# A deeper ring of buffers for the weight cast of a fused state-space and feed-forward kernel

### What is the reference?

```python
xn = _layernorm(x, axis=-1)                       # x: 16 x 2048 x 1024, float32
# attention part
xB = jnp.einsum('bsd,nd->bsn', xn, B)             # 128 states
state = jnp.tanh(state @ A.T + xb_t)              # 2048 steps, one after the other
out = jnp.einsum('bsn,dn->bsd', states, C) + D * xn
attn = _layernorm(out + xn) * gamma + beta
# feed-forward part (ternary weights, 1024 -> 4096 -> 4096 -> 4096 -> 1024)
h = silu(_tlin(xn, w1_w, w1_s)) * _tlin(xn, w2_w, w2_s)
h = gelu(_tlin(h, h1_w, h1_s))
h = gelu(_tlin(h, h2_w, h2_s))
return x + attn + _tlin(h, w3_w, w3_s)
```

### Which lines change?

The two load slots in `cin` become four slots in a new buffer `cinr`, with a semaphore each; loads are issued up to three units ahead of the unit being cast; `cout` grows from two slots to four, and a cast waits for the store of the unit four before instead of all stores up to the unit two before.

```diff
-        cout = sb1("cout", [128, 2 * 1024], BF16)
+        cinr = sb1("cinr", [128, 4 * 1024], F32)
+        cout = sb1("cout", [128, 4 * 1024], BF16)
...
+        clsems = (cl, clB, clC, clD)
+        L4N = {}
+        S2N = {}
+        lcur = [0]
+
         def emit_cast(nunits):
-            for _ in range(nunits):
+            target = min(cast_idx[0] + nunits, NCU)
+            while cast_idx[0] < target:
                 u = cast_idx[0]
-                if u >= NCU:
-                    return
                 cast_idx[0] += 1
-                src, dst = cast_units[u]
-                slot = u % 2
-                if u < 2:
-                    wait("sync", cv0, CV0_CONSTS)
-                wait("sync", cv, u - 1)
-                c2 = cin[:, slot * 1024:(slot + 1) * 1024]
-                clx = cl if slot == 0 else clB
-                ldn = dop("sync", lambda e, s=src, d=c2: e.dma_start(d, s), clx)
-                wait("vector", clx, ldn)
-                a_, b_ = csn(u - 2)
-                wait("vector", cs, a_)
-                wait("vector", csB, b_)
+                while lcur[0] < min(u + 4, NCU):
+                    v = lcur[0]
+                    lcur[0] += 1
+                    sl = v % 4
+                    wait("sync", cv, v - 3)
+                    L4N[v] = dop("sync", lambda e, s=cast_units[v][0],
+                                 d=cinr[:, sl * 1024:(sl + 1) * 1024]: e.dma_start(d, s),
+                                 clsems[sl])
+                slot = u % 4
+                wait("vector", clsems[slot], L4N[u])
+                if u >= 4:
+                    wait("vector", cs if (u - 4) % 2 == 0 else csB, S2N[u - 4])
                 cn = op("vector", lambda e, sl=slot: e.tensor_copy(
                     cout[:, sl * 1024:(sl + 1) * 1024],
-                    cin[:, sl * 1024:(sl + 1) * 1024]), cv)
+                    cinr[:, sl * 1024:(sl + 1) * 1024]), cv)
                 wait("sync", cv, cn)
-                dop("sync", lambda e, d=dst, sl=slot: e.dma_start(
+                S2N[u] = dop("sync", lambda e, d=cast_units[u][1], sl=slot: e.dma_start(
                     d, cout[:, sl * 1024:(sl + 1) * 1024]), cs if u % 2 == 0 else csB)
```

More of the change, by code:

```diff
@@ L133, in _build @@
                  "v1", "mmT", "v2", "mmB", "xb", "ac", "smm",
-                 "cl", "clB", "cv", "cs", "csB", "x2", "mmC", "v5g", "v5",
+                 "cl", "clB", "clC", "clD", "cv", "cs", "csB", "x2", "mmC", "v5g", "v5",
                  "sc2", "v5b", "wl", "wlB", "wh", "mmL", "scL", "vL",
@@ L139, in _build @@
         (cld, cv0, cmm, x0, v0, sc0, v0b, x1, v1, mmT, v2, mmB, xb, ac,
-         smm, cl, clB, cv, cs, csB, x2, mmC, v5g, v5, sc2, v5b, wl, wlB, wh,
-         mmL, scL, vL, mmH, scH, mmW, vW, mmC2, vC2, mmT3, v3, x3, x4,
-         mmF, v7, vout, sout, sdbg) = (SM[n] for n in names)
+         smm, cl, clB, clC, clD, cv, cs, csB, x2, mmC, v5g, v5, sc2, v5b,
+         wl, wlB, wh, mmL, scL, vL, mmH, scH, mmW, vW, mmC2, vC2, mmT3,
+         v3, x3, x4, mmF, v7, vout, sout, sdbg) = (SM[n] for n in names)
         sbT = lambda n, shp, dt: es.enter_context(nc.sbuf_tensor(n, shp, dt))
@@ L482, in _build @@
             cld, cv0, cmm, x0, v0, sc0, v0b, x1, v1, mmT, v2, mmB, xb,
-            ac, smm, cl, clB, cv, cs, csB, x2, mmC, v5g, v5, sc2, v5b)]
+            ac, smm, cl, clB, clC, clD, cv, cs, csB, x2, mmC, v5g, v5,
+            sc2, v5b)]
         for eng in ("sync", "vector", "scalar", "gpsimd", "tensor"):
```

### What did one profiled run look like?

The page is one execution under the profiler, slowest core; times in us unless marked ns, Lnnn a source line. Parts: engine busy times, 40 slices in busy tenths (PEclk is TensorE's granted clock), DMA queues, the critical chain, the costliest instruction groups (busy, mean ns, idle before and its releaser), DMA issues.

```text
span 8453.5 us, 83380 instructions; the slowest of 8 cores (8392.6 to 8453.5 us)
## 1 busy us (share of the span) xinstructions
PE 5866.0 (69%) x27786; PEld 2808.0 (33%) x27786; DVE 1572.7 (19%) x2510; ACT 1449.9 (17%) x4870; POOL 105.4 (1%) x196
## 2 busy tenths in 40 slices
PE   0443332323224996999599699869969977996996
PEld 0332211212112443444244244434424433442443
DVE  2312121212124002300500320140032014004101
ACT  0064444434320100100010011011001001100100
POOL 0000000000000000000000000000000000000000
PEclk9999999999999997999799799989979988997998
DMA  3334555555554443444344344334434433443443
GB/s 100 93 107 146 136 136 133 134 136 132 134 135 118 145 154 110 140 150 149 102 150 151 107 142 150 139 115 149 153 106 142 153 130 120 151 153 102 147 150 112
DMA packets 288304, 1122.41 MB, mean 133 GB/s; under 512 B 32532, under 2 KB 33813, under 8 KB 214168
## 3 DMA queue, kind: packets, MB, share of 16 engines
q1 hardware_dynamic: 260248, 1016.40, 37.7%
q0 software_dynamic: 27648, 100.68, 3.8%
HBM read 1007.90 MB, written 109.05 MB: 132 GB/s over the span
## 4 chain that ended last, share of the span: by engine, by line
PE 57%; DVE 5%; DMA 4%; issue 2%; ACT 0%; SPq 0%; POOL 0%; DVEq 0%; POOLq 0%; ACTq 0%
PE pE L633 42%; PE pA L571 5%; PE pB L576 4%; PE pG L662 3%; PE pH L662 3%; DMA xrb<-x 2%; DMA l1ring<-w2b 2%; PE pA L514 1%; DVE xnbt L523 1%; DVE t2b L716 0%; DVE t2b L702 0%; DVE t1b L705 0%; DVE t1b L713 0%; DVE t1b L719 0%; DVE t2b L709 0%
## 5 line engine op out<-in xcount | busy, mean ns | idle before, releaser
L633 PE MATMUL pE<-hbuf,hring 128*128 128x512 bf16 x8192 | 1787.7, 382 | 30.0 <-DVE hbuf L602 28.8
L633 PE MATMUL pE<-g1buf,hring 128*128 128x512 bf16 x8192 | 1769.5, 379 | 7.4 <-ACT g1buf L640 7.4
L424 PE MATMUL pE<-states,atb 128*128 128x1 bf16 x4094 | 653.6, 163 | 729.1 <-ACT states L428 667.7
L633 PEld LDWEIGHTS pE<-hbuf,hring 128*128 128x128 bf16 x8192 | 804.9, 98 | 1012.7 <-issue 59.6
L428 ACT ACTIVATE states<-pE,xB 128x1 bf16<-128x1 f32 x4094 | 915.9, 262 | 1291.8 <-PE pE L424 1247.0
L633 PEld LDWEIGHTS pE<-g1buf,hring 128*128 128x128 bf16 x8192 | 800.9, 98 | 976.1 <-issue 11.9
L424 PEld LDWEIGHTS pE<-states,atb 128*128 128x128 bf16 x4094 | 427.5, 104 | 963.8 <-issue 855.0
L670 DVE TENSOR_SCALAR ffn_fm<-pG,w3spk_s 128x512 f32<-128x512 f32 x32 | 24.0, 751 | 3780.4 <-PE pG L662 3780.4
L369 PE MATMUL pG<-ctb,states 128*128 128x512 bf16 x32 | 18.7, 585 | 797.0 <-DVE cstmp L378 796.8
L571 PE MATMUL pA<-xnbt,l1ring 128*128 128x512 bf16 x2048 | 500.1, 388 | 99.0 <-DMA l1ring<-w2b 57.5
L347 DVE CAST cout<-cin 128x1024 bf16<-128x1024 f32 x352 | 244.3, 694 | 1713.6 <-DMA cin<-h2t 638.0
(11 more groups left out here) (75 smaller groups left out, 2024.1 us busy)
## 6 DMA issues: line engine op xcount, KB each, us to landing
hring<-h1b SPq DMA_DIRECT2D x256, 1024.0 KB, 4.9
hring<-h2b SPq DMA_DIRECT2D x256, 1024.0 KB, 4.8
xrb<-x POOLq DMA_DIRECT2D x160, 512.0 KB, 4.1
cin<-h1t SPq DMA_DIRECT2D x128, 512.0 KB, 4.4
cin<-h2t SPq DMA_DIRECT2D x128, 512.0 KB, 4.5
l1ring<-w1b SPq DMA_DIRECT2D x256, 256.0 KB, 2.7
l1ring<-w2b SPq DMA_DIRECT2D x256, 256.0 KB, 2.9
hring<-w3b SPq DMA_DIRECT2D x64, 1024.0 KB, 4.9
```

Of the source, the lines that this page charges most:

```text
L424: mn = op("tensor", lambda e, p=pscan, s=sl, cc=col: e.matmul(p[:, s:s + 1], atb[:], states[:, cc - 1:cc], start=True, stop=True), smm)
L633: op("tensor", lambda e, p=pe_, s=hs, kk=k, r=rsrc: e.matmul(p[:, 0:512], hslot(s)[:, kk * 128:(kk + 1) * 128], r[:, kk * 512:(kk + 1) * 512],
```

### How long did it take before?

| quantity | value |
|---|---|
| time, median of 3 runs | 8460.57 us (8440.25 to 8834.0) |
| profiled execution, its time | 8455.05 us |
| profiled execution, its span (slowest core) | 8453.5 us |
| spans of the eight cores | 8392.6 to 8453.5 us |
| TensorE matmul busy | 5866.0 us (69%) |
| VectorE busy | 1572.7 us (19%) |
| ScalarE busy | 1449.9 us (17%) |
| moved by DMA | 1122.41 MB, mean 133 GB/s |
| first and last cast start | 392.6 and 2597.8 us |

### What was predicted before the run?

The scan was to bound the first phase: from 391 us, 16 blocks of 91 end at 1847; output chunks and 80 us of last casts give 1952, not 2612. So 8460 - 660 = 7800 us, range 7720 to 7990.

### What happened to the run time?

Change in run time: -8.2%.

The changed kernel takes 0.9184 of the time of the kernel before, with a 95% interval of 0.9167 to 0.92. A part of the runs of both kernels was in a disturbed, slower state and is left out of this ratio: the other 5 and 7 have means of 7757.4 us and 8446.7 us, 689 us apart, while the medians of all 9 and 10 runs are 7778.96 us and 8453.29 us.

The account below looks back on a forecast made before the run.

Parts of the forecast that it names:

- The casts and not the scan set the pace before: First phase before the change: 22 casts, each about 5 us after the last, make blocks 134.7 us; the scan needs 86.
- The scan takes over: First phase after the change: the scan bounds each block at 89 to 93 us, 86 plus some 3 for the exchange.
- The transfers lie close beneath it: First phase after the change: transfers need 70 us a block, 134.7 us at a DMA share of 0.52, below the scan.
- The last 22 casts at 3.6 us: End of the first phase, behind the last scan block: 22 casts at about 3.6 us add 80 us, ending at 1952.
- The strongest way to no gain: First-phase loads: memory gives eight cores no more than share 0.52, 133 GB/s; time stays about 8440 us; within 2%: 0.04.
- Its milder form: First phase: stores queue behind three loads and hold the issuing queue; 4.3 us a cast, 108 a block, 8070 us total.
- The second phase is unchanged and lies behind the first: After the first phase: the second lies wholly behind it, so all 660 us saved reach the end.

### Why was the prediction right?

The main cause: before the change only one weight load was under way at a time, because SyncE, which issues in order, came to load u+1 only behind store u and so behind cast u. Each of the 352 units therefore cost the whole way from a load's issue to its landing (4.4 us at the median) and the cast and the issues behind it, about 5.7 us a cast, and the scan, which needs VectorE once a block, stood and waited: 796.8 us in all at the output product. The whole change took 0.9184 of the time before. With loads ahead alone (four slots for them, the stores as before) the kernel took 0.9185; with the stores' part alone it took 0.9994. With two load slots and two output slots as before and one load issued ahead it took 7770.88 us in one run, where the whole change took 7749 to 7779 us. The lever was the second load in flight; the other two slots brought about 10 us at the end of the first phase in the profiles (1912 us, not 1922), which one run cannot show in the time.

Point by point:

- The casts and not the scan set the pace before. Right, though a cast came every 5.8 us in the block read and not every 5 or so. A block took 134.7 us before and 90.0 us after, and TensorE's wait for VectorE fell from 796.8 to 102.1 us. The cores show it too: the last scan step lay between 2372.4 and 2412.1 us before, as the transfers of each core went, and between 1819.4 and 1822.7 us after, as a chain of fixed steps does.
- The scan takes over, at 89 to 93 us a block, 91 in the sum. Right, a little high. Measured are 90.0 us in the block shown, and (1820 - 391) / 16 = 89.3 us over all, the first blocks without output products included. A block is 128 x 0.67 = 86 us plus about 4 us for the exchange at the output product. With loads of half the size it was still 89.9 us: the transfers do not pace it.
- The transfers lie close beneath it, 70 us a block by the DMA share before (0.52 of 134.7 us, on core 6). Right, and about right in size. Windows of the changed kernel (busy us and instructions of PE, PEld, DVE, ACT and POOL, granted clock, DMA share, GB/s), the first on core 6, the others on core 1:

```profile
1000.00:1500.00 500.00, 237.35 (x1444) 149.89 (x1443) 152.85 (x217) 317.01 (x1419) 6.33 (x12) 1.00 0.74 203
```

```profile
1030.00:1090.00 60.00, 27.81 (x177) 18.29 (x176) 11.80 (x17) 36.94 (x178) 0.00 (x0) 1.00 1.02 238
1013.00:1103.00 90.00, 42.12 (x260) 26.97 (x260) 26.76 (x38) 53.32 (x256) 1.06 (x2) 1.00 0.89 204
```

  On the same core and over the same 500 us the share is 0.74, which is 67 us of a 90 us block. Over the eight cores it is 0.71 to 0.84, 64 to 76 us. A single block can read more: the one on core 1 has 0.89, 80 us, and its stretch of casts alone 1.02. A second way to the same term goes by rates: a block moves 204 GB/s x 90 us = 18.4 MB, and while casts run (1030 to 1090 us) the eight cores move 228 to 266 GB/s, so that a block's transfers take 69 to 81 us without a pause. Either way the scan lies above, by 9 us or more.
- The last 22 casts at 3.6 us, 80 us. Mis-sized: from 1834.21 us to the next chunk at 1902.49 us they took 68 us, 3.1 us each. With the shorter blocks this puts the end of the phase at 1917 us (1912 us over the cores) where 1952 us was forecast. On the other side the figure of before was read from the slowest core, about 2612 us, where the middle of the cores is 2582 us. The two partly cancel, and that is luck: 660 us were forecast, 670 us are measured between the middles of the phase's end, 696 us between its slowest cores and 689 us in the time (8446.7 and 7757.4 us).
- The strongest way to no gain, that the share of 0.52 is all that eight cores get together. It did not happen: 201 to 203 GB/s on the eight cores in the 500 us that had 133 to 137 GB/s.
- Its milder form, stores that queue behind loads and cost 4.3 us a cast. A store does land later, 6.2 us after its issue and not 3.5 us (medians), but with loads ahead and only two output slots, where casts wait for those stores, a cast still came every 3.43 us. A block has room for (90.0 - 12.7 - 0.6) / 21 = 3.65 us a cast before the scan is held up (12.7 us of output chunks, 0.6 us for the last cast).
- The second phase is unchanged and lies behind the first. Right: 5822 to 5847 us before and 5827 to 5860 us after.

The Trainium skill (DMA: Bandwidth & Descriptors, Anatomy of one DMA) gives, for transfers issued from GpSimd, a fixed part of about 2.0 us and bytes / 436e3, and says that the fixed part is mostly completion latency. Applied to the 512 KB loads here, which SyncE issues, it makes about 3.2 us, an estimate from that page; this case's trace has a median of 4.4 us and a shortest of 3.4 us, with stores and seven other cores beside it. In kind the runs agree: with a second load under way the period of a cast fell from 5.7 to 3.3 us (means over all cores) while a load's own landing grew only from 4.4 to 5.2 us, so a large part of a landing is time that another load can share. The Trainium skill (DMA: Bandwidth & Descriptors, Bandwidth) and its page HBM Reference (Specifications) give about 358 GB/s as a core's share when both cores of a pair stream. The runs here do not put that to the test: over the 60 us from 1030 us, with all eight cores casting, the highest rate of a core was 276 GB/s, in the run with the loads' part alone.

### What carries over to other kernels?

Where one queue issues loads and stores in order, ask for each load not whether its slot is free but what stands ahead of it in the queue; two slots give no overlap when the load of the second waits behind the store of the first. Size the depth by the chain that will take over: here a block had room for 3.65 us a cast, two loads in flight gave 3.3 us on average, with VectorE last in 9 of 112 blocks, and four gave 2.8 us, a slack that only the last 22 casts used. Before adding to what now runs beneath, look at which side waits at the meeting point (here idle time on VectorE ahead of the chunk, not on TensorE), since it tells which of the two is worth work next.

### What did the runs show that was not expected?

- The gain with depth is strongly bent. One load in flight gave a cast every 5.7 us, two 3.3 us, four 2.8 us (means over the blocks of all cores; 5.8, 3.5 and 3.1 us in the blocks shown), while the median landing of a load rose from 4.4 to 5.2 and 6.8 us.
- The DMA share is a rough measure. For the same block it differs from core to core, 0.71 to 0.84 with four loads in flight over 500 us, and over 60 us of casts it does not follow the rate: 1.02 at 238 GB/s on one core, 0.97 at 266 GB/s on another, and, over 35 us, 0.81 at 249 GB/s with loads of half the size. A share above 1 is no proof that the engines can move no more, and a term that rests on it is better taken from several cores and blocks.
- A new wait need not cost anything: with two output slots the page puts nearly all idle time before the casts on stores, up to 6 us at a time, and the time of the kernel is the same (0.9185 and 0.9184 of the time before).
